# Attention keys placed by a ones-and-zeros matmul for eight of sixteen heads; query and weight work spread over four blocks

## The chip, the cores and the metric

One core of one Trainium2 chip runs the whole program. The metric is the device time of one execution in microseconds. PE is TensorE, DVE VectorE, ACT ScalarE, POOL GpSimd, and SP the engine that issues all DMAs here, in one queue.

## What is computed

One transformer layer on 4096 tokens of 256 channels, 16 heads of 16 channels. Keys and values come from a sequence halved by a convolution of three taps with stride 2.

```python
h = layernorm(x)
q = h @ q_w.T + q_b                      # 4096 x 256
xd = conv3_stride2(h, conv_w) + conv_b   # 2048 x 256, each channel by itself
k = xd @ k_w.T + k_b
v = xd @ v_w.T + v_b
att = softmax(q k^T / sqrt(16))          # per head, 4096 x 2048
x = x + (att v) @ out_w.T + out_b
x = x + ffn(layernorm(x))                # ternary weights 256 -> 1024 -> 256, plus rank 16
```

## The kernel before, in words

**The loop.** 32 blocks (8 chunks of 512 queries, times 4 groups of 4 heads) of 16 steps each. A step (`exponentials`, `score_tile`, `times_v`) takes 128 keys: PE makes four score tiles (one per head, 128 keys by 512 queries, L462), ACT turns each into exponentials (L995), and PE multiplies those by the values one step later (L481). A score tile carries its row's maximum already: keys have rows of minus one, queries rows with the maximum in two parts. So the maxima of a block must be known before its first step. They are made a block ahead by `max_scores`: 32 units a block, each two matmuls (L441) into one of two wide buffers and one reduction by DVE (L751); `combine_max`, POOL's `split_max`, PE's `place_max` (L452), a copy by ACT (L983) and four small DMAs (L1382) put the maxima into the queries' rows. Block 0's 32 units, and six of block 1, run before the loop.

**Layout.** Score matmuls run on float32r operands in two parts: a rounded half and the rest. A head's 16 channels stand three times in one 64-row half of the partitions (`K_PART` 0, 1, 0), so keys and queries must be moved from 16 rows a head to that layout. Before, this goes through DRAM: `split` makes the two halves, `store_parts` (L1343) stores them and waits until they have landed, and six loads (L1353) bring them back in place.

**Before the loop.** The sequence comes in four slices of 1024 tokens (512 keys): layer norm by ACT and POOL, transposes on PE (L386) copied out by ACT (L942), the convolution on DVE (L720, L725), keys (L396) and values (L410) on PE. `keys_of_slice` on SP makes for each slice two round trips through DRAM, one for each 128 channels, eight in all, with one pair of buffers for each half of the channels; the first queries go the same way in between. `place_max(0)` stands behind all of them in SP's queue.

**Work beside the loop.** An order written out by hand says what else each step does. `query_at` gives the queries of pairs 1 to 15 (512 queries by 128 channels each, four float32 matmuls, L422) to every second step of blocks 0 and 1. `segments` gives 24 pieces that make the ternary weights of the feed-forward part: two before the loop and one a step, steps 1 to 11, in blocks 2 and 3. POOL does the ternary arithmetic (L1183 to L1194), PE turns the rows (L505, L506, L517). From block 4 on, `segments` holds the projection and feed-forward of the chunk just finished.

**Banks.** Score tiles and all such extra work share a ring of three PSUM banks, lent in a fixed order by `BankTable`; PE waits until a bank's last reader has emptied it. For a query that was ACT (L960).

```python
query_at = {(b, kt): 1 + (b * KT + kt) // 2 for b in range(2) for kt in range(1, KT, 2)
            if (b * KT + kt) // 2 + 1 < NB // 2}
```

Of the kernel before, what the change touches and what calls it, by code (L numbers as in the profile page):

```python
# [54 lines left out]
def build_layer(nc, x, q_wT, q_b, k_wT, k_b, v_wT, v_b, conv_w, conv_b, o_wT, o_b,  # L55
# [32 lines left out]
    NF = 4  # L88
# [6 lines left out]
    with ExitStack() as ctx:  # L95
# [25 lines left out]
        with nc.sbuf_tensor("full", [P, CH], F32) as full, \  # L121
                nc.sbuf_tensor("part", [P, HALVES, CH], F32R) as part, \
                nc.sbuf_tensor("qw", [P, KC, C], F32) as qw:
            pass
# [4 lines left out]
        xds = [prep[:, i * KC * SK:(i + 1) * KC * SK].rearrange("p (k n) -> p k n", k=KC) for i in range(2)]  # L129
# [10 lines left out]
              (ring[:, 0:ST * C], ring[:, ST * C:2 * ST * C], x_slice2[:, :], x_slice3[:, :])]  # L140
        relu = sb("relu", [P, BANK])
        mrows = sb("mrows", [P, CH])
        split_full = (full[:, :], oT[:, :])
        split_parts = ([part[:, j, :] for j in range(HALVES)],
                       [mrows[:, :].bitcast(F32R), ow[:, :, :].rearrange("p k c -> p (k c)").bitcast(F32R)])
# [15 lines left out]
        kb = sb("kb", [P, KC])  # L161
        cw = sb("cw", [P, KC, 3])
# [18 lines left out]
        k_parts = nc.dram_tensor("k_parts", [HALVES, C, NK], F32).ap()  # L181
# [6 lines left out]
        s_kout = [sem(f"s_kout{i}") for i in range(2 * NSC)]  # L188
# [19 lines left out]
        s_parts = [sem(f"s_parts{i}") for i in range(2)]  # L208
# [26 lines left out]
        key_uses = [[("k", s, c) for c in range(KC)] for s in range(NSC)]  # L235
        value_uses = [[("v", s, pair) for pair in range(SK // P // 2)] for s in range(NSC)]
        prologue = [*turns[0], *turns[1], *key_uses[0], ("q", 0), *value_uses[0], *turns[2], *key_uses[1],
                    *value_uses[1], *turns[3], *key_uses[2], *key_uses[3], *value_uses[2], *value_uses[3]]
# [6 lines left out]
        STAGE_KT = (3, 5, 7, 9, 11, 15)  # L245

# [23 lines left out]
        def free_of(c, i):  # L270
# [5 lines left out]
        query_at = {(b, kt): 1 + (b * KT + kt) // 2 for b in range(2) for kt in range(1, KT, 2)  # L276
                    if (b * KT + kt) // 2 + 1 < NB // 2}
        segments = {}
        pending = [(-1, i) for i in range(WEIGHT_SEGS)]
        early_weights, pending = pending[:2], pending[2:]  # L280
        for b in range(2, NB):
            for kt in (range(1, KT - LEAD) if b < NG else STAGE_KT):
                now = []
                if kt == 3 and b % NG == 0:
# [16 lines left out]
        for i in (0, 1):  # L301
            for key in weight_uses(i):
                table.lend(key)
        table.lend(("place", 0))
# [27 lines left out]


        split_at = [{}, {}]
        for i, key in enumerate([("k", 0, 0), ("q", 0), ("k", 1, 0), ("k", 2, 0), ("k", 3, 0)] +
                                [("q", p) for p in range(1, NB // 2)]):
            split_at[0][key] = i
        for s in range(NSC):
            split_at[1]["k", s, 1] = s
        split_order = [{i: key for key, i in d.items()} for d in split_at]  # L340

        def split_engines(key):

            if key[0] == "k":
                return ("vector", "vector") if key[2] == 0 and key[1] < 2 else ("scalar", "gpsimd")
            return ("scalar", "vector") if key[1] == 0 else ("gpsimd", "gpsimd")

        def store_of(key):

            if key[0] == "k":  # L350
                return s_kout[2 * key[1] + key[2]], HALVES * 16
            return s_qout[key[1] % 2], HALVES * 16 * (key[1] // 2 + 1)
# [6 lines left out]
        def tensor(e):  # L359
# [18 lines left out]
            def turn_slice(s):  # L378
                for h in range(ST // QT):
                    e.wait_ge(s_const, 9 * 16)  # L380
                    e.wait_ge(s_xn_act, (s * ST + (h + 1) * QT) // 2)
                    e.wait_ge(s_xn_pool, (s * ST + (h + 1) * QT) // 2)
                    for k in range(KC):
                        i, bank = lend(("turn", s, h, k))
                        for j in range(QT):
                            ins = e.transpose(bank[:, j * P:(j + 1) * P],  # L386
                                              xs[s][:, h * QT + j, k * P:(k + 1) * P], ident[:, :])
                        ins.then_inc(s_filled[i], 1)

            def keys_of_slice(s):  # L390
                xd = xds[s % 2]
                e.wait_ge(s_conv, 6 * (s + 1))
                for c in range(KC):
                    i, bank = lend(("k", s, c))
                    for k in range(KC):
                        ins = e.matmul(bank, kw[:, k, c * P:(c + 1) * P], xd[:, k, :], start=(k == 0),  # L396
                                       stop=(k == KC - 1))
                    ins.then_inc(s_filled[i], 1)

            def values_of_slice(s, beside=0):  # L400
                nonlocal early
                xd = xds[s % 2]
                for pair in range(SK // P // 2):
                    i, bank = lend(("v", s, pair))
                    for j in range(2):
                        if j:
                            early = max_scores(early, early + beside)
                        o, kt = bank[:, j * C:(j + 1) * C], pair * 2 + j
                        for k in range(KC):
                            ins = e.matmul(o, xd[:, k, kt * P:(kt + 1) * P], vw[:, k, :], start=(k == 0),  # L410
                                           stop=(k == KC - 1))
                    ins.then_inc(s_filled[i], 1)
                    early = max_scores(early, early + beside)

            def queries_of(pair):
                c, hc = pair // KC, pair % KC
                i, bank = lend(("q", pair))
                if pair == 0:
                    for k in range(KC):
# [190 lines left out]
            turn_slice(0)  # L610
            turn_slice(1)
            keys_of_slice(0)
            queries_of(0)
            values_of_slice(0)
            turn_slice(2)
            keys_of_slice(1)
            values_of_slice(1)
            turn_slice(3)
            keys_of_slice(2)
            early = max_scores(early, early + 8)  # L620
            keys_of_slice(3)
            early = max_scores(early, early + 8)
            values_of_slice(2, 4)
            values_of_slice(3, 4)
            weights(0)
            weights(1)
            early = max_scores(early, 2 * (BLOCK_UNITS + PER_STEP))
            place_max(0)
            early = max_scores(early, 2 * before_loop)
# [55 lines left out]
        def vector(e):  # L685
# [19 lines left out]
            def convolve(s):  # L705
                xd = xds[s % 2]
# [4 lines left out]
                if s >= 2:  # L711
                    for pair in range(SK // P // 2):
                        i, n = USE["v", s - 2, pair]
                        e.wait_ge(s_filled[i], n + 1)
# [14 lines left out]
            def split(key):  # L729


                which = 1 if key[0] == "k" and key[2] == 1 else 0
                n = split_at[which][key]
                copier, _ = split_engines(key)
                i, k = USE[key]
                whole, parts = split_full[which], split_parts[which]
                if copier == "vector":
                    e.wait_ge(s_emptied[i], k + 1)
                    if n:
                        e.wait_ge(*store_of(split_order[which][n - 1]))  # L740
                    e.tensor_copy(parts[0], whole).then_inc(s_parts[which], 1)
                e.wait_ge(s_parts[which], 2 * n + 1)
                e.tensor_tensor(parts[1], whole, parts[0].bitcast(F32), ALU.subtract).then_inc(s_parts[which], 1)
# [47 lines left out]
            def lower_w1(f):  # L791
# [3 lines left out]
                if f == 0:  # L795
                    e.wait_ge(s_parts[0], 2 * len(split_at[0]))
                    for par in range(2):
# [737 lines left out]
```

## Time and profile before

| what | value |
|---|---|
| median of 3 runs | 1756.95 us (1755.73 to 1760.02) |
| the profiled execution | 1758.82 us, span 1756.9 us, mean granted clock 0.967 |
| PE busy | 1663.9 us, 95% |
| DVE busy | 1358.3 us, 77%, of it 1237.1 us in 1024 reductions of L751 |
| ACT busy | 1249.5 us, 71%, of it 1087.3 us in exponentials (L995) |
| POOL busy | 412.2 us, 23% |
| PEclk over 40 slices | `9858996899999999999999999999999999999998` |
| PE busy tenths over 40 slices | `4759999999999999999999999999999999999996` |

A slice is 43.9 us. The granted clock is the share of 2.4 GHz that TensorE was given: 1.00 is 2.4 GHz, 0.50 is 1.2 GHz. In the first three slices PE is not full; from the fourth on it is, and the clock is below full in some of the first eight only.

### The profile page before, as it was taken

How to read it: one execution, taken by the hardware profiler on the slowest of the kernel's cores; microseconds unless marked ns; L12 is line 12 of the kernel's file. 1: busy time of each engine (PE TensorE's matmuls, PEld its weight loads, DVE VectorE, ACT ScalarE, POOL GpSimd, SP SyncE). 2: the span in 40 equal slices, each digit the busy share in tenths (PEclk: the TensorE clock that was granted, in tenths of full speed). 3: DMA queues.
4: the chain of work that ended last, by engine and by line, in shares of the span. 5: the costliest groups of instructions: out<-in, count | busy, mean ns of one | idle time of the engine just before them, and what ended most of it. 6: DMA issues, size and time to landing. Idle time of an engine off the chain costs nothing. (4 is left out here: it accounts for less than half of the span.)

```text
span 1756.9 us, 35950 instructions
## 1 busy us (share of the span) xinstructions
PE 1663.9 (95%) x13298; PEld 703.9 (40%) x13298; DVE 1358.3 (77%) x1381; ACT 1249.5 (71%) x2308; POOL 412.2 (23%) x523
## 2 busy tenths in 40 slices
PE   4759999999999999999999999999999999999996
PEld 3323344343443444344443444344434344344435
DVE  5567776788779977898779877898789877987604
ACT  4206774778768787778768777777778777877782
POOL 6132236412300132012300231013201230013203
PEclk9858996899999999999999999999999999999998
DMA  6852120010102010010101010010101010200000
GB/s 172 148 93 78 74 76 19 13 32 2 19 2 44 2 19 2 14 32 2 20 7 38 2 20 1 24 22 2 19 14 32 2 20 2 43 2 2 2 25 12
DMA packets 35675, 50.67 MB, mean 29 GB/s; under 512 B 4852, under 2 KB 19588, under 8 KB 35476
## 3 DMA queue, kind: packets, MB, share of 16 engines
q1 hardware_dynamic: 35504, 48.37, 12.5%
q8 instruction: 109, 1.79, 0.4%
q14 instruction: 62, 0.51, 0.1%
HBM read 30.83 MB, written 16.78 MB: 27 GB/s over the span
## 5 line engine op out<-in xcount | busy, mean ns | idle before, releaser
L751 DVE TENSOR_REDUCE maxes<-wide 128x2 f32<-128x1024 f32 x1024 | 1237.1, 1224 | 269.8 <-PE wide L441 268.9
L995 ACT ACTIVATE ring<-bank 128x512 f32<-128x512 f32 x2011 | 1087.3, 596 | 272.6 <-PE bank L462 190.3
L441 PE MATMUL wide<-keys,queries 48*128 48x512 f32 x2048 | 758.8, 460 | 27.8 <-DVE maxes L751 11.9
L462 PE MATMUL bank<-queries,keys 50*128 50x512 f32 x2011 | 753.1, 452 | 12.0 <-ACT ring L995 9.0
L481 PE MATMUL bank<-ring,values 128*17 128x256 f32 (+1 forms) x7680 | 634.4, 403 | 3.6 <-ACT ring L995 2.7
L462 PEld LDWEIGHTS bank<-queries,keys 50*128 50x128 f32 x2011 | 310.9, 187 | 476.4 <-ACT ring L995 324.1
L441 PEld LDWEIGHTS wide<-keys,queries 48*128 48x128 f32 x2048 | 306.5, 189 | 50.9 <-issue 50.6
L481 PEld LDWEIGHTS bank<-ring,values 128*17 128x17 f32 x7680 | 127.5, 95 | 329.3 <-issue 238.4
L1254 POOL TENSOR_TENSOR relu<-relu 128x512 f32<-128x512 f32 x56 | 58.3, 1040 | 251.7 <-ACT relu L1049 251.4
L1176 POOL TENSOR_SCALAR mparts<-maxs 128x16 fp32r<-128x16 f32 x32 | 7.0, 218 | 415.7 <-DVE maxs L759 396.0
L1258 POOL TENSOR_TENSOR hidden<-relu,hidden 128x512 fp32r<-128x512 f32 x56 | 71.8, 1283 | 4.7
L570 PE MATMUL bank<-hidden,w 128*128 128x512 f32 x240 | 64.8, 408 | 0.0
L1049 ACT ACTIVATE relu<-bank 128x512 f32<-128x512 f32 x56 | 33.4, 597 | 41.5 <-PE bank L561 41.5
L1222 POOL TENSOR_TENSOR x<-x,ob_all 128x1024 f32<-128x1024 f32 x8 | 19.0, 2372 | 158.5 <-DMA x<-x 158.5
L570 PEld LDWEIGHTS bank<-hidden,w 128*128 128x128 f32 x240 | 42.9, 188 | 17.1 <-ACT ring L995 5.1
L1127 POOL TENSOR_SCALAR rstd<-meanvar 128x2 f32<-128x2 f32 (+1 forms) x20 | 5.0, 252 | 157.5 <-DVE meanvar L698 152.8
L561 PE MATMUL bank<-xT_hi,w_hi 128*128 128x512 f32 x116 | 41.9, 443 | 0.0
L1245 POOL TENSOR_SCALAR xT_hi<-attnT 128x512 fp32r<-128x512 f32 x14 | 8.6, 617 | 132.4 <-ACT attnT L1022 132.4
L561 PE MATMUL bank<-xT_hi,w_lo 128*128 128x512 f32 x116 | 36.4, 395 | 0.0
L561 PE MATMUL bank<-xT_lo,w_hi 128*128 128x512 f32 x116 | 36.3, 393 | 0.0
L983 ACT COPY mrows<-bank 128x512 f32<-128x512 f32 x32 | 19.0, 593 | 24.0 <-PE bank L452 24.0
L1256 POOL TENSOR_SCALAR hidden<-relu 128x512 fp32r<-128x512 f32 x56 | 34.6, 618 | 4.9
(132 smaller groups left out, 910.2 us busy)
## 6 DMA issues: line engine op xcount, KB each, us to landing
queries<-q_parts SPq DMA_DIRECT2D x96, 128.0 KB, 4.2
q_parts<-part SPq DMA_DIRECT2D x32, 256.0 KB, 2.0
keys<-k_parts SPq DMA_DIRECT2D x48, 128.0 KB, 4.6
x<-x SPq DMA_DIRECT2D x8, 512.0 KB, 5.9
out<-x SPq DMA_DIRECT2D x16, 256.0 KB, 2.2
ring<-x SPq DMA_DIRECT2D x2, 1024.0 KB, 6.8
x_slice<-x SPq DMA_DIRECT2D x2, 1024.0 KB, 11.3
k_parts<-part SPq DMA_DIRECT2D x8, 256.0 KB, 5.5
```

What stands on the lines that cost most here:

```text
L441: ins = e.matmul(bank[:, half * BANK:(half + 1) * BANK], queries[rows, b % SLOTS, gp, q * P:(q + 1) * P], keys[rows, b % NG * GP + gp, at ...
L462: e.matmul(bank, keys[rows, b % NG * GP + g // 2, kt * P:(kt + 1) * P], queries[rows, b % SLOTS, g // 2, :]).then_inc(s_score, 1)
L481: ins = e.matmul(pv_bank[32 * g:32 * g + VW, cols], values[:, kt, b % NG * G + g, :], probs[(G * step + g) % RING][:, cols], start=(kt == ...
L561: ins = e.matmul(bank, w[:, k, at], xT[:, k, :], start=(n == 0 and k == 0), stop=(n == 2 and k == KC - 1))
L570: ins = e.matmul(banks[i], w2[:, f, k * P:(k + 1) * P], hidden[:, j, f, :], start=(f == 0 and j == 0), stop=(f == FT - 1 and j == HALVES - 1))
L751: e.tensor_reduce(maxes[:, b % 2, q, 2 * gp:2 * gp + 2, at], wide[n % 2][:, :].rearrange("p (j n) -> p j n", j=2), AX_X, ALU.max) \
L983: e.copy(mrows[:, :], bank).then_inc(s_emptied[i], 1)
L995: e.activation(probs[n % RING], banks[USE["s", n][0]], ACT.Exp).then_inc(s_exp, 1)
L1049: e.activation(relu[:, :], bank, ACT.Relu).then_inc(s_emptied[i], 1)
L1254: e.tensor_tensor(buf, buf, buf, ALU.mult).then_inc(s_hidden, 1)
L1256: e.tensor_scalar(hidden[:, 0, f, :], buf, 1.0, 1.0, ALU.mult, ALU.mult).then_inc(s_hidden, 1)
L1258: e.tensor_tensor(hidden[:, 1, f, :], buf, hidden[:, 0, f, :].bitcast(F32), ALU.subtract) \
```

## The change

**Keys.** The key channels fall into two halves of 128. For the first (heads 0 to 7, used by blocks 0 and 1 of each chunk) the two rounded parts stay on the chip (`kpart`). `place_keys` multiplies them on PE by `sel`, a matrix of ones and zeros, into the placed layout, four banks of two float32r matmuls for each slice, and ACT copies these out with a bias that writes the rows of minus one. For the second half (blocks 2 and 3) the way through DRAM stays; those four round trips now follow the queries in SP's queue. `max_scores` waits for placed keys in blocks 0 and 1 and for the loads in blocks 2 and 3.

**Convolution.** Slices 2 and 3 move from DVE to ACT (`scale_taps`, six operations a slice) and POOL (`add_taps`, four).

**Order.** The first queries are made directly after slice 0 is turned; units of maxima are mixed with the turning of slices 2 and 3, the keys, their placement and the values, two units at a time; values of slice 3 follow `place_max(0)`.

**Queries.** The first rounded part is written by ACT straight from PSUM (`round_queries`), the second by DVE (`lower_queries`), which empties the bank now; the scale is put into the weights once.

**Spread.** Queries at steps 1, 4, 7 and 10 of blocks 0 to 3; weight pieces at steps 0, 3, 5, 8, 11 and 14 of the same blocks, none before the loop.

```diff
-        query_at = {(b, kt): 1 + (b * KT + kt) // 2 for b in range(2) for kt in range(1, KT, 2)
-                    if (b * KT + kt) // 2 + 1 < NB // 2}
+        QUERY_KT = (1, 4, 7, 10)
+        WEIGHT_KT = (0, 3, 5, 8, 11, 14)
+        query_at = {(p // len(QUERY_KT), QUERY_KT[p % len(QUERY_KT)]): p + 1 for p in range(NB // 2 - 1)}
...
-        early_weights, pending = pending[:2], pending[2:]
-        for b in range(2, NB):
-            for kt in (range(1, KT - LEAD) if b < NG else STAGE_KT):
+        for b in range(NB):
+            for kt in (WEIGHT_KT if b < NG else STAGE_KT):
...
+            def place_keys(s):
+                emptied(("k", s, 0))
+                e.wait_ge(s_sel, len(K_PART))
+                for hp in range(HC):
+                    i, bank = lend(("sel", s, hp))
+                    for j in range(HALVES):
+                        ins = e.matmul(bank, sel[:, j, hp, :], kpart[:, j, :], start=(j == 0), stop=(j == HALVES - 1))
+                    ins.then_inc(s_filled[i], 1)
...
-                        if b == 0:
-                            e.wait_ge(s_kin[at], 12 * 16)
+                        if b < NG and (b == 0 or q == 0):
+                            if b < NG // KC:
+                                emptied(("sel", at, b * GP + gp))
+                            else:
+                                e.wait_ge(s_kin[at], 6 * 16)
...
+            turn_half(0, 0)
+            turn_half(0, 1)
+            queries_of(0)
+            turn_half(1, 0)
+            turn_half(1, 1)
+            keys_of(0, 0)
+            keys_of(0, 1)
+            place_keys(0)
+            for h in range(2):
+                turn_half(2, h)
+                early = max_scores(early, early + 4)
+            for c in range(KC):
+                keys_of(1, c)
+                early = max_scores(early, early + 4)
+            place_keys(1)
+            for h in range(2):
+                turn_half(3, h)
+                early = max_scores(early, early + 4)
+            for c in range(KC):
+                keys_of(2, c)
+                early = max_scores(early, early + 4)
+            place_keys(2)
+            for c in range(KC):
+                keys_of(3, c)
+                early = max_scores(early, early + 4)
+            place_keys(3)
+            for s in range(2):
+                for pair in range(2):
+                    values_of(s, pair)
+                    early = max_scores(early, early + 4)
+            early = max_scores(early, 2 * BLOCK_UNITS)
+            for pair in range(2):
+                values_of(2, pair)
+            early = max_scores(early, early + 4)
             place_max(0)
+            for pair in range(2):
+                values_of(3, pair)
             early = max_scores(early, 2 * before_loop)
...
+            def lower_queries(pair):
+                i, k = USE["q", pair]
+                hc = pair % KC
+                parts = query_parts(pair)
+                e.wait_ge(s_qhalf, pair + 1)
+                e.scalar_tensor_tensor(out=parts[1], in0=banks[i], scalar=qbs[:, hc:hc + 1],
+                                       in1=parts[0].bitcast(F32), op0=ALU.add, op1=ALU.subtract) \
+                    .then_inc(s_emptied[i], 1)
...
+            lower_queries(0)
             convolve(0)
-            split(("k", 0, 0))
             stats_of_slice(3)
+            lower_keys(0)
             convolve(1)
...
+            reduce_max(0, 6)
+            lower_keys(1)
+            reduce_max(6, 14)
+            lower_keys(2)
+            reduce_max(14, 18)
+            lower_keys(3)
+            reduce_max(18, BLOCK_UNITS)
...
-            keys_of_slice(0)
             store_queries(0)
             load_queries(0)
-            keys_of_slice(1)
-            keys_of_slice(2)
-            keys_of_slice(3)
+            for s in range(NSC):
+                keys_of_slice(s)
```

## Rows read from the trace of the kernel before

**Rows 1.** Timeline of SP's queue before the loop: start, duration, line, operation, count.

```profile
33.27 2.67 SPq L1353 DMA_DIRECT2D keys<-k_parts  x6
...
105.58 3.10 SPq L1353 DMA_DIRECT2D keys<-k_parts  x6
...
128.71 2.47 SPq L1382 DMA_DIRECT2D queries<-mrows  x4
```

**Rows 2.** Timeline of PE before the loop; idle time before and its releaser in brackets.

```profile
62.74 0.73 PE L441 MATMUL wide<-keys,queries 48*128 48x512 f32 x4
...
126.98 1.09 PE L452 MATMUL bank<-ident,mparts 128*128 128x128 f32 x4 [1.02 <-POOL mparts L1179]
...
132.33 0.79 PE L462 MATMUL bank<-queries,keys 50*128 50x512 f32 x1 [0.20 <-DMA queries<-mrows]
```

**Rows 3.** Timeline of ACT, the copy of a block's sums, blocks 0 to 3.

```profile
195.06 0.59 ACT L1004 COPY oT<-bank 128x512 f32<-128x512 f32 x1
249.21 0.59 ACT L1004 COPY oT<-bank 128x512 f32<-128x512 f32 x1
316.51 0.59 ACT L1004 COPY oT<-bank 128x512 f32<-128x512 f32 x1
367.15 0.58 ACT L1004 COPY oT<-bank 128x512 f32<-128x512 f32 x1
```

**Rows 4.** Timeline of PE in blocks 1 to 3.

```profile
201.48 0.66 PE L490 MATMUL bank<-ident,oT 128*128 128x128 f32 x4
...
204.51 1.98 PE L422 MATMUL bank<-xnT,qw 128*128 128x512 f32 x4
...
211.33 1.98 PE L422 MATMUL bank<-xnT,qw 128*128 128x512 f32 x4
...
264.11 0.48 PE L505 MATMUL bank<-ident,prep 128*128 128x128 f32 x2
...
265.76 0.63 PE L481 MATMUL bank<-ring,values 128*17 128x256 f32 x8
...
269.61 0.46 PE L505 MATMUL bank<-ident,prep 128*128 128x128 f32 x2 [1.32 <-ACT ring L995]
...
294.42 1.05 PE L481 MATMUL bank<-ring,values 128*17 128x256 f32 x8
...
340.67 1.09 PE L517 MATMUL bank<-ident,prep 128*128 128x128 f32 x4 [1.97 <-POOL prep L1191]
```

**Rows 5.** Busy time in two stretches: PE, PEld, DVE, ACT, POOL, then PEclk, DMA, GB/s.

```profile
72.00:76.00 4.00, 1.81 (x8) 0.89 (x6) 3.01 (x3) 0.00 (x0) 0.00 (x0) 0.79 1.05 139
276.00:280.00 4.00, 4.00 (x18) 1.94 (x18) 1.14 (x6) 0.59 (x2) 3.57 (x6) 0.50 0.00 0
```

**Rows 6.** Timeline of POOL in block 2, first operation of two weight pieces.

```profile
269.60 0.93 POOL L1183 TENSOR_SCALAR prep<-prep,wstats 128x256 f32<-128x256 f32 x1
...
275.09 0.93 POOL L1183 TENSOR_SCALAR prep<-prep,wstats 128x256 f32<-128x256 f32 x1
```

**Rows 7.** Timeline of ACT before the loop: the first keys.

```profile
28.80 0.67 ACT L955 ACTIVATE full<-bank,kb 128x512 f32<-128x512 f32 x1
```

**Rows 8.** Timeline of DVE before the loop.

```profile
29.97 0.69 DVE L743 TENSOR_TENSOR part<-full,part 128x512 fp32r<-128x512 f32 x1
...
115.89 9.13 DVE L751 TENSOR_REDUCE maxes<-wide 128x2 f32<-128x1024 f32 x8
```

**Rows 9.** Timeline of PE: turning, keys, values of a slice; a float32r pair in block 5.

```profile
21.35 1.94 PE L386 MATMUL bank<-ident,ring 128*128 128x128 f32 x8 [3.51 <-ACT ring L934]
...
43.34 3.75 PE L396 MATMUL bank<-prep,kv_w 128*128 128x512 f32 x8
46.92 3.62 PE L410 MATMUL bank<-kv_w,prep 128*128 128x256 f32 x16
...
426.61 0.73 PE L561 MATMUL bank<-xT_hi,w_hi 128*128 128x512 f32 x2
```

**Rows 10.** Timeline of POOL before the loop: a subtraction of 512 columns.

```profile
31.00 1.28 POOL L1158 TENSOR_TENSOR ow<-oT,mrows 128x512 fp32r<-128x512 f32 x1 [1.94 <-ACT mrows L966]
```

More of the change, by code:

```diff
@@ L87, in build_layer @@
     HN = HT * P
-    NF = 4
+    HC = HP // KC
     AHEAD = 3
@@ L120, in build_layer @@
         w1_hi = sb("w1_hi", [P, KC, F], F32R)
-        with nc.sbuf_tensor("full", [P, CH], F32) as full, \
-                nc.sbuf_tensor("part", [P, HALVES, CH], F32R) as part, \
-                nc.sbuf_tensor("qw", [P, KC, C], F32) as qw:
+        with nc.sbuf_tensor("sel", [P, HALVES, HC, P], F32R) as sel, \
+                nc.sbuf_tensor("kpart", [P, HALVES, CH], F32R) as kpart:
             pass
@@ L207, in build_layer @@
         s_conv = sem("s_conv")
-        s_parts = [sem(f"s_parts{i}") for i in range(2)]
+        s_taps = sem("s_taps")
+        s_conv_pool = sem("s_conv_pool")
+        s_sel = sem("s_sel")
+        s_minus_col = sem("s_minus_col")
+        s_khalf = sem("s_khalf")
+        s_kparts = sem("s_kparts")
+        s_qhalf = sem("s_qhalf")
         s_values = sem("s_values")
@@ L331, in build_layer, with query_parts, tap_buf, stored @@
         USE = table.at
[L334 to L352, printed above, removed]
+        def query_parts(pair):
+            return [queries[:, SLOTS - 1, j, :] if pair == 0 else xT_lo[:, j, :] for j in range(HALVES)]
+        def tap_buf(s, k, i):
+            return probs[4 * (s - 2) + 2 * k + i // 2]
+        def stored(pair):
+            return s_qout[pair % 2], HALVES * 16 * (pair // 2 + 1)
         def norm_group(c, h):
@@ L390, in keys_of_slice @@
[L390 to L396, printed above, removed]
-                                       stop=(k == KC - 1))
[L398 to L413, printed above, removed]
@@ new lines, in turn_half @@
+            def turn_half(s, h):
+                e.wait_ge(s_const, 9 * 16)
+                e.wait_ge(s_xn_act, (s * ST + (h + 1) * QT) // 2)
+                e.wait_ge(s_xn_pool, (s * ST + (h + 1) * QT) // 2)
+                for k in range(KC):
+                    i, bank = lend(("turn", s, h, k))
+                    for j in range(QT):
+                        ins = e.transpose(bank[:, j * P:(j + 1) * P], xs[s][:, h * QT + j, k * P:(k + 1) * P],
+                                          ident[:, :])
+                    ins.then_inc(s_filled[i], 1)
@@ new lines, in keys_of @@
+            def keys_of(s, c):
+                if s < 2:
+                    e.wait_ge(s_conv, 6 * (s + 1))
+                else:
+                    e.wait_ge(s_conv_pool, 2 * KC * (s - 1))
+                i, bank = lend(("k", s, c))
+                for k in range(KC):
+                    ins = e.matmul(bank, kw[:, k, c * P:(c + 1) * P], xds[s][:, k, :], start=(k == 0),
+                                   stop=(k == KC - 1))
+                ins.then_inc(s_filled[i], 1)
+            def place_keys(s):
[5 more added lines that the diff above has]
+                        ins = e.matmul(bank, sel[:, j, hp, :], kpart[:, j, :], start=(j == 0), stop=(j == HALVES - 1))
+                    ins.then_inc(s_filled[i], 1)
@@ L415, in queries_of, with values_of @@
+            def values_of(s, pair):
+                i, bank = lend(("v", s, pair))
+                for j in range(2):
+                    o, kt = bank[:, j * C:(j + 1) * C], pair * 2 + j
+                    for k in range(KC):
+                        ins = e.matmul(o, xds[s][:, k, kt * P:(kt + 1) * P], vw[:, k, :], start=(k == 0),
+                                       stop=(k == KC - 1))
+                ins.then_inc(s_filled[i], 1)
             def queries_of(pair):
@@ L727, in convolve, with lower_keys @@
                         done += 1
[L729 to L743, printed above, removed]
+            def lower_keys(s):
+                i, k = USE["k", s, 0]
+                e.wait_ge(s_khalf, s + 1)
+                e.scalar_tensor_tensor(out=kpart[:, 1, :], in0=banks[i], scalar=kb[:, 0:1],
+                                       in1=kpart[:, 0, :].bitcast(F32), op0=ALU.add, op1=ALU.subtract) \
+                    .then_inc(s_emptied[i], 1)
[6 more added lines that the diff above has]
+                                       in1=parts[0].bitcast(F32), op0=ALU.add, op1=ALU.subtract) \
+                    .then_inc(s_emptied[i], 1)
             def reduce_max(first, end):
@@ L942, in turn_slice, with scale_taps @@
                         e.copy(xnT[:, k, at:at + BANK], bank).then_inc(s_emptied[i], 1)
-            def split(key):
-                which = 1 if key[0] == "k" and key[2] == 1 else 0
-                n = split_at[which][key]
-                copier, _ = split_engines(key)
-                i, bank = filled(key)
-                whole, parts = split_full[which], split_parts[which]
-                if n:
-                    e.wait_ge(s_parts[which], 2 * n)
-                if key[0] == "k":
-                    e.activation(whole, bank, ACT.Identity, bias=kb[:, key[2]:key[2] + 1], scale=1.0) \
-                        .then_inc(s_emptied[i], 1)
-                else:
-                    hc = key[1] % KC
-                    e.wait_ge(s_qbs, 1)
-                    e.activation(whole, bank, ACT.Identity, bias=qbs[:, hc:hc + 1], scale=SCALE) \
-                        .then_inc(s_emptied[i], 1)
-                if copier == "scalar":
-                    e.wait_ge(s_emptied[i], USE[key][1] + 1)
-                    if n:
-                        e.wait_ge(*store_of(split_order[which][n - 1]))
-                    e.copy(parts[0], whole).then_inc(s_parts[which], 1)
+            def scale_taps(s):
+                for k in range(KC):
+                    for h in range(ST // QT):
+                        i, n = USE["turn", s, h, k]
+                        e.wait_ge(s_emptied[i], n + 1)
+                    tap = [xnT[:, k, s * SC + i:s * SC + i + 2 * SK - 1:2] for i in range(3)]
+                    e.activation(xds[s][:, k, :], tap[1], ACT.Identity, bias=cb[:, k:k + 1], scale=cw[:, k, 1:2])                         .then_inc(s_taps, 1)
+                    for i in (0, 2):
+                        e.activation(tap_buf(s, k, i), tap[i], ACT.Identity, bias=0.0, scale=cw[:, k, i:i + 1])                             .then_inc(s_taps, 1)
@@ new lines, in round_keys, with copy_keys @@
+            def round_keys(s):
+                i, bank = filled(("k", s, 0))
+                e.activation(kpart[:, 0, :], bank, ACT.Identity, bias=kb[:, 0:1], scale=1.0).then_inc(s_khalf, 1)
+            def copy_keys(s):
+                i, bank = filled(("k", s, 1))
+                if s:
+                    e.wait_ge(s_kparts, 2 * s)
+                e.activation(oT[:, :], bank, ACT.Identity, bias=kb[:, 1:2], scale=1.0).then_inc(s_emptied[i], 1)
+                e.wait_ge(s_emptied[i], USE["k", s, 1][1] + 1)
+                if s:
+                    e.wait_ge(s_kout[s - 1], HALVES * 16)
+                e.copy(kparts1[0], oT[:, :]).then_inc(s_kparts, 1)
@@ new lines, in place_keys, with round_queries @@
+            def place_keys(s):
+                for hp in range(HC):
+                    i, bank = filled(("sel", s, hp))
+                    e.wait_ge(s_minus_col, 2)
+                    e.activation(keys[:, hp, s * SK:(s + 1) * SK], bank, ACT.Identity, bias=minus[:, 0:1], scale=1.0) \
+                        .then_inc(s_emptied[i], 1)
+            def round_queries(pair):
+                i, bank = filled(("q", pair))
+                hc = pair % KC
+                e.wait_ge(s_qbs, 1)
+                if pair > 1:
+                    e.wait_ge(*stored(pair - 1))
+                e.activation(query_parts(pair)[0], bank, ACT.Identity, bias=qbs[:, hc:hc + 1], scale=1.0) \
+                    .then_inc(s_qhalf, 1)
@@ L1028, in turn_attn @@
                     e.wait_ge(s_filled[i], k + 1)
+                else:
+                    for par in range(2):
+                        e.wait_ge(s_qout[par], HALVES * 16 * (NB // 4))
                 turn(("ta", c, h), h)
@@ L1293, in gpsimd @@
             normalise_slice(2)
-            split(("k", 0, 1))
             norm_of_slice(3)
             normalise_slice(3)
+            lower_keys(0)
+            add_taps(2)
+            lower_keys(1)
+            add_taps(3)
+            lower_keys(2)
+            lower_keys(3)
             add_value_bias(0)
-            split(("k", 1, 1))
             add_value_bias(1)
-            for s in (2, 3):
-                split(("k", s, 0))
-                split(("k", s, 1))
+            split_max(0)
             add_value_bias(2)
             add_value_bias(3)
-            weights(0)
-            weights(1)
-            split_max(0)
             for step in range(STEPS):
@@ L1335, in load_slice @@
                 e.dma_start(xs[s], x[s * SC:(s + 1) * SC, :].rearrange("(t p) c -> p t c", p=P)).then_inc(s_x[s], 16)
-            def store_parts(key, dst):
-                which = 1 if key[0] == "k" and key[2] == 1 else 0
-                n = split_at[which][key]
-                landed, total = store_of(key)
-                for j in range(HALVES):
-                    e.wait_ge(s_parts[which], 2 * n + j + 1)
-                    e.dma_start(dst[j], split_parts[which][j].bitcast(F32)).then_inc(landed, 16)
-                e.wait_ge(landed, total)
@@ L1357, in store_queries @@
[L1357 to L1361 removed]
+                for j in range(HALVES):
+                    e.wait_ge(s_kparts, 2 * s + j + 1)
+                    e.dma_start(k_parts[j, :, cols], kparts1[j].bitcast(F32)).then_inc(s_kout[s], 16)
+                e.wait_ge(s_kout[s], HALVES * 16)
@@ L1473, in sync @@
                 store(LAST, h)
-            for s in range(2 * NSC):
+            for s in range(NSC):
                 e.wait_ge(s_kout[s], HALVES * 16)
```

193 lines of the change are left out of this document (84 added, 109 removed).

## The prediction

> **What bounds the kernel now.** I read the time in three parts: up to the first score tile, blocks 0 to 3, and the rest. The rest runs the same instructions in the same order in both kernels, so only the first two can change.
>
> *Before the loop.* I read SP's queue first. Eight round trips of keys through DRAM follow one another, first loads at 33.27, last at 105.58, seven intervals of 10.3 us with the queries' trip among them [rows 1]. PE's first unit of maxima starts at 62.74; the place step, with 32 units done, at 126.98; the first score tile at 132.33 [rows 2]. DVE needs 1.14 us a unit when fed [rows 8], 36.5 us for 32; it was fed over 64 us. So DMA latency in one queue bounds this part.
>
> *Blocks 0 to 3.* The copy of a block's sums comes one step, 2.4 us, into the next block. So block 4 starts at 364.75, and blocks 0 to 3 took 60.3, 54.15, 67.3 and 50.64 us, 232.4 together [rows 2, 3]. PE is full there at 2.4 GHz. From query to query are two steps, 6.82 us; less 1.98 for the query, a step is 2.42 [rows 4]. A block is 16 x 2.42 + two sets of four transposes at 0.66 = 40.0. A query adds 1.98, a weight piece with matmuls 1.65 (264.11 to 265.76), a turning of the second weights 0.66 [rows 4]. Without a wait and at full clock the four blocks need 160.0 + 15 x 1.98 + 8 x 1.65 + 4 x 0.66 = 205.5.
>
> The excess is 26.9 us: 4.5 in block 0 (starts at 1.2 GHz), 0.3 in block 1, 14.1 in block 2 and 8.0 in block 3. The cause in blocks 2 and 3 is POOL. It needs 5.49 us for a piece [rows 6], PE only 2.42 + 1.65 = 4.07 for a step with one. PE waits 1.32 us in block 2 and 1.97 in block 3 [rows 4]; behind these waits the clock falls to 0.50 although PE is busy 4.00 of 4 us [rows 5], and eight value matmuls take 1.05 instead of 0.63 [rows 4]. Most of the excess is the lower clock, not the waits themselves.
>
> **Part 1: up to the first score tile.** Keys of slice 0 were copied at 28.80 [rows 7]; the same ACT normalisation stands ahead of them, and DVE's new work (0.69 for the query part, about 1 for small set-up) comes ahead of the convolution, so I keep 29. Rounding 0.67, DVE's lower half 0.69 [rows 8], then the placement: PE 2 matmuls of 0.37 a bank [rows 9], four ACT copies of 0.67. Block 0's banks are there at 32, all at 34.5. The queries, stored from 21, need one round trip of at most 10.3 us: 31.5 and hidden. First unit at 34 instead of 62.74.
>
> PE's list from there to the place step: four half turns at 1.94, 7.8; keys of three slices at 3.75, 11.3; 24 placing matmuls at 0.37, 8.8; values of three slices at 3.62, 10.9 [rows 9]; 34 units at 0.73 for two, 12.4 [rows 2]. Sum 51.2, end 85.2. DVE's list starts at 35 after its second convolution: 32 x 1.14 + 3 x 0.69 = 38.6, end 74. So PE becomes the longer of the two; the handovers come on top. I run the order through: PE waits some 2 us for ACT at the second slice's placement (there ACT has four copies, six taps and a normalisation queued), 0.7 at the fourth, because its copy waits until the third slice's store has landed, and 4 x (1.14 - 0.37) = 3.1 for DVE at units 28 to 31, where nothing else is mixed in. Place step at 91; from it to the first score were 5.35 us [rows 2], with the values of slice 3 (3.62) beside it. **Loop start 96.5.**
>
> Operations that the trace does not show. Taps on ACT: 0.67, as a copy with a bias [rows 7], up to twice that for the strided read; the upper end adds 4 us to PE's wait on slice 2 and hides the rest. I take 0.67, the same engine and size. POOL's adds: 1.28 [rows 10] to twice that; four a slice, done before PE wants them at the one, 5 us late for one slice at the other; I take 1.28. The placing matmul cannot cost less than half of 0.37, so the sum could fall by 4. Four stores and loads stay on SP: the last trip begins near 68, when POOL's lower half is ready, ends near 78, and the place step's DMAs are wanted at 92. With that cover gone by 10 us, it would set the start. These loads are first used by block 2's units, late in block 0. POOL's ternary work ahead of the first `split_max` goes away; the first three loads of weight rows now stand in SP's queue behind the place step's DMAs, and the first piece that turns such rows comes at step 5, so some 14 us of steps hide them.
>
> **Part 2: blocks 0 to 3.** PE's work is the same. The least distance of two weight pieces is two steps and a query, 2 x 2.42 + 1.98 + 1.65 = 8.5 against POOL's 5.49, so both waits go, and with them what set off the lower clock. ACT and POOL have slack there; DVE gets 15 x 0.69, 10 us in some 208, with 32 x 1.14 = 36.5 used of each 40.
>
> A new wait: a query's bank is now emptied by ACT and then DVE, 0.67 + 0.69 after PE's last matmul, where it was 0.67. PE comes back to that bank after a value group and two score tiles, about 1.8 us on. Behind it on PE stand the score tiles, and ACT waits for those. From below this costs 0. Above, DVE has one unit of 1.14 in hand, 1.2 a query, 18 together. The weight pieces' bank already goes ACT, then DVE, and no wait stands behind those before POOL's [rows 4], so I take 0.2 each: **3 us**. A second one is the clock. Whether the loop starts at 2.4 GHz is open: units 28 to 31 leave PE idle two thirds of the time, and in 72 to 76 the clock fell with PE busy 1.81 of 4 [rows 5]. If it does not recover, block 0's old 4.5 us stay.
> The Trainium skill, TensorE: Matmul & The Clock Gate, Part 1, says the clock is low by default and that activity releases it. By that rule the values just behind would lift it and nothing be lost; the trace of block 2, full at 0.50, does not bear that out for the loop's own mix, and by it the start would be 101.
>
> **The sum.** Block 4 starts at 96.5 + 205.5 + 3 = 305.0 instead of 364.75: 59.7 us less. The profiled execution took 1758.82 (span 1756.9 and 1.9 around it), the median of the runs is 1.87 below it; from the median, 1756.95 - 59.7 = **1697**.
>
> **Rivals.**
> - *The loop keeps its low clock* (some other wait sets it off, since 1 to 2 us sufficed): excess 26.9 stays, loop start as forecast. Gain 35.8, 1721. For it: once low, it stayed low for a gap-free stretch [rows 5]. Against: block 1 ran seven queries with 0.3 excess.
> - *The clock falls before the loop.* PE's list at 1.05/0.63 of its time is 85.5 instead of 51.2, start 131; block 0 loses 4.5, the rest is as forecast. Gain 21, 1736. Against: PE's list is nearly dense, while before it had long idle stretches.
> - *A transfer still bounds.* The last key trips end 10 us later than the place step wants: 1707.
> - *Slower: the query's bank.* Each query stalls PE long enough to drop the clock, until the next query three steps on: 7.26 x 0.67 + 1.98 x 0.67 = 6.2 us, fifteen times 93. Net 33 slower, 1790. It decides from ten of fifteen on. For it: 1.32 us sufficed in block 2. Against: the weight pieces' bank.
>  The Trainium skill, TensorE: Matmul & The Clock Gate, "A second HAM failure mode: psum-queue depth-cycling", describes short idles between matmul groups that cycle through banks as enough to make the clock swing; no run here shows it without a wait of 1 us or more.
>
> **How the numbers follow.** Forecast 0.63, low clock in the loop 0.20, before the loop 0.08, transfer 0.05, slower 0.04. Low end: DVE's list alone, 74 + 0.2 + 5.35 = 79.6, and no query cost give 1677; I take 1680. High end: the first rival's 1721 with its query cost, 1724. That leaves out 0.12 of rivals and some of the forecast's own edges. 0.3% (5 us) is about what a measurement of this kernel can tell from no change. Faster: all but the last rival and a remainder, 0.95; same 0.01; slower 0.04.
>
> **What would show it.** First unit of maxima near 34, place step near 91, first score tile near 96; no wait on loads of keys ahead of it; PE's busy share before the loop near full and its clock at 1.00. Copies of sums 50 to 53 us apart in blocks 0 to 3, with no wait of 1 us on POOL. Blocks 4 on unchanged. A start after 105, a 0.50 stretch in blocks 0 to 3, or score tiles that wait on DVE's lower query part would prove the step wrong.

## The result and the profile after

| | before | after |
|---|---|---|
| median (range) | 1757.78 us (1755.73 to 1760.02) | 1717.14 us (1714.91 to 1721.85) |
| ratio, 95% interval | | 0.9772 (0.9745 to 0.9799) |
| profiled execution, span | 1758.82, 1756.9 us | 1714.91, 1713.1 us |
| mean granted clock | 0.967 | 0.986 |
| first unit, place step, first score tile | 62.74, 126.98, 132.33 | 32.47, 87.07, 94.49 |
| blocks 0, 1, 2, 3 | 60.3, 54.2, 67.3, 50.6 | 63.1, 60.4, 55.4, 47.7 |
| block 4 starts | 364.75 | 321.1 |

The change is 40.6 us faster, forecast were 59.7. The profiled spans differ by 43.8 us and block 4 starts 43.65 us earlier, so all of it lies ahead of block 4. The start gave 37.8 us, blocks 0 to 3 only 5.8. (The profiled execution of the changed kernel is the fastest of its four, so the spans differ by more than the medians.)

Timeline of PE in the changed kernel, the rows that answer to [rows 2] and [rows 4]; in brackets idle time before, and what ended it:

```profile
32.47 0.73 PE L445 MATMUL wide<-keys,queries 48*128 48x512 f32 x4
...
80.34 6.13 PE L411 MATMUL bank<-kv_w,x_slice 128*128 128x256 f32 x16
...
87.07 0.66 PE L456 MATMUL bank<-ident,mparts 128*128 128x128 f32 x4
...
94.49 0.40 PE L466 MATMUL bank<-queries,keys 50*128 50x512 f32 x1
...
118.65 0.46 PE L509 MATMUL bank<-ident,prep 128*128 128x128 f32 x2 [0.93 <-ACT ring L1038]
...
205.87 0.80 PE L445 MATMUL wide<-keys,queries 48*128 48x512 f32 x2 [2.64 <-DVE maxes L770]
...
271.58 0.80 PE L445 MATMUL wide<-keys,queries 48*128 48x512 f32 x2 [3.90 <-DVE maxes L770]
```

No row ahead of the loop waits for a load of keys. In block 1 and again in block 2 PE stands for DVE, 2.64 and 3.90 us, longer than it ever stood for POOL before (1.32 and 1.97) [rows 4]. The copies of sums that answer to [rows 3]:

```profile
160.03 0.59 ACT L1047 COPY oT<-bank 128x512 f32<-128x512 f32 x1 [0.64 <-PE bank L485]
220.39 0.59 ACT L1047 COPY oT<-bank 128x512 f32<-128x512 f32 x1
275.80 0.59 ACT L1047 COPY oT<-bank 128x512 f32<-128x512 f32 x1 [1.27 <-PE bank L485]
323.51 0.59 ACT L1047 COPY oT<-bank 128x512 f32<-128x512 f32 x1
```

The clock, with columns as in [rows 5] (the number before DMA share and GB/s is the granted clock):

```profile
76.00:80.00 4.00, 2.18 (x8) 1.06 (x8) 4.00 (x5) 0.00 (x0) 0.25 (x1) 0.80 0.07 20
...
84.00:88.00 4.00, 4.00 (x20) 2.91 (x18) 1.05 (x1) 1.41 (x3) 2.00 (x2) 0.84 0.00 0
...
92.00:96.00 4.00, 1.95 (x9) 0.92 (x9) 4.00 (x4) 0.60 (x1) 1.06 (x1) 0.94 0.38 98
96.00:100.00 4.00, 3.81 (x11) 1.44 (x11) 3.82 (x5) 1.68 (x3) 0.00 (x0) 0.50 0.00 0
...
204.00:208.00 4.00, 2.13 (x13) 0.68 (x13) 3.65 (x7) 0.60 (x1) 3.14 (x2) 0.59 0.02 4
208.00:212.00 4.00, 4.00 (x24) 1.85 (x20) 1.58 (x2) 1.68 (x4) 3.81 (x3) 0.50 0.00 0
...
268.00:272.00 4.00, 0.42 (x2) 0.45 (x4) 3.29 (x6) 0.32 (x1) 1.57 (x1) 0.70 0.02 6
```

Four falls: at units 28 to 31 (the values behind them take 6.13 instead of 3.62 us), at the start of the loop, and behind each of the two waits.

What DVE stands for is a load. `scales` of the second weight matrix (L795) waits for its rows, which SP fetches in the same step; such a load lands 3.6 us after its issue (median, profile of the changed kernel). Timelines of SP and of DVE in the changed kernel:

```profile
199.27 0.45 SPq L1459 DMA_DIRECT2D prep<-w_proj  x1
...
262.63 2.41 SPq L1434 DMA_DIRECT2D queries<-mrows  x4
265.08 0.40 SPq L1459 DMA_DIRECT2D prep<-w_proj  x1
```

```profile
202.94 1.22 DVE L795 TENSOR_REDUCE wstats<-prep 128x1 f32<-128x1024 f32 x1 [1.54 <-DMA prep<-w_proj]
...
268.64 1.22 DVE L795 TENSOR_REDUCE wstats<-prep 128x1 f32<-128x1024 f32 x1 [3.09 <-DMA prep<-w_proj]
```

The first load stands in SP's queue behind the store of step 10's query, the second behind the place step's four DMAs of step 13. Before, SP's queue had neither ahead of it there, and the second load went out 3.6 us ahead of DVE's reduction, which did not wait (timelines of SP and DVE before):

```profile
327.78 0.33 SPq L1407 DMA_DIRECT2D prep<-w_proj  x1
```

```profile
331.42 1.21 DVE L776 TENSOR_REDUCE wstats<-prep 128x1 f32<-128x1024 f32 x1
```

### The profile page after: what moved, and what is told of

It reads as the page before. It is cut to its first block and busy times, and to the rows that moved or that the text cites. A ratio compares the mean times of both kernels' runs of the same rounds, so it can differ in the third digit from the quotient of the medians.

```text
span 1713.1 us, 35991 instructions
## 1 busy us (share of the span) xinstructions
PE 1647.3 (96%) x13330; PEld 696.8 (41%) x13330; DVE 1360.0 (79%) x1387; ACT 1265.8 (74%) x2333; POOL 393.3 (23%) x503
## 5 line engine op out<-in xcount | busy, mean ns | idle before, releaser
L445 PE MATMUL wide<-keys,queries 48*128 48x512 f32 x2048 | 748.0, 452 | 13.4 <-DVE maxes L770 12.9
L445 PEld LDWEIGHTS wide<-keys,queries 48*128 48x128 f32 x2048 | 302.8, 186 | 34.0 <-issue 33.3
L423 PE MATMUL bank<-xnT,qw 128*128 128x512 f32 x64 | 33.4, 647 | 0.0
```

The lines of the kernel that those rows point to most:

```text
L445: ins = e.matmul(bank[:, half * BANK:(half + 1) * BANK], queries[rows, b % SLOTS, gp, q * P:(q + 1) * P], keys[rows, b % NG * GP + gp, at ...
```

## The experiments

Every edit is on the changed kernel, unless another is named. Times are medians; ratios are to the kernel before, run on the same chip, with their 95% interval.

**e1: the two loads earlier.**

```diff
-                elif i >= 2 + FT and (i - 2 - FT) % 7 == 0:
-                    c = (i - 2 - FT) // 7
+                if i + 1 in (2 + FT, 2 + FT + 7):
+                    c = (i + 1 - 2 - FT) // 7
```

> The two loads of the second weight matrix are issued one weight piece earlier in SP's queue (three steps), nothing else changes. Theory A (the changed kernel's lost time in blocks 1 and 2 is DVE standing in its queue for these loads, PE waiting for DVE's maxima 2.64 and 3.90 us, and the low clock behind it): both waits are gone, block 1 falls from 60.4 to 54.5-55.5 and block 2 from 55.4 to 49.5-50.5, no 0.50 clock between 200 and 280; about 1706, 11 us less than the changed kernel. Theory B (the queries' bank, held until DVE has read it, or the denser mix itself lets the clock fall): blocks 1 and 2 stay within 2 us of 60.4 and 55.4, about 1717.

1713.01 us (1704.57 to 1714.54), ratio 0.9735 (0.9707 to 0.9762). DVE's wait for the load is gone, and PE's two waits fall to 1.00 and 0.71 us (timeline of PE); what is left is DVE's own 1.7 us for the scales.

```profile
207.26 0.50 PE L445 MATMUL wide<-keys,queries 48*128 48x512 f32 x2 [1.00 <-DVE maxes L770]
...
272.91 0.51 PE L445 MATMUL wide<-keys,queries 48*128 48x512 f32 x2 [0.71 <-DVE maxes L770]
```

Block 2 took 50.9 us, 0.4 over theory A's range; block 1 took 61.8, as theory B had it. The stretches of e1 show why: the clock fell behind the wait of 1.00 us, was still low at 220, and stayed up behind that of 0.71.

```profile
204.00:208.00 4.00, 3.00 (x27) 1.03 (x25) 3.90 (x8) 2.62 (x5) 2.28 (x4) 0.96 0.00 0
208.00:212.00 4.00, 4.00 (x25) 1.51 (x24) 2.60 (x3) 2.27 (x4) 3.84 (x3) 0.50 0.01 4
220.00:224.00 4.00, 4.00 (x24) 1.27 (x16) 3.09 (x3) 2.55 (x5) 0.74 (x1) 0.50 0.00 0
272.00:276.00 4.00, 2.90 (x19) 1.06 (x19) 4.00 (x4) 2.58 (x6) 3.82 (x3) 1.00 0.00 0
```

Of its four executions three took 1713.0 to 1714.5 at a mean clock of 0.985 to 0.987, one 1704.57 at 0.993. So the same program has two outcomes 8.4 us apart.

**e2: values of slice 2 among the units.**

```diff
-            for s in range(2):
+            for s in range(3):
                 for pair in range(2):
                     values_of(s, pair)
                     early = max_scores(early, early + 4)
-            early = max_scores(early, 2 * BLOCK_UNITS)
-            for pair in range(2):
-                values_of(2, pair)
             early = max_scores(early, early + 4)
```

> Values of slice 2 are mixed among units 24 to 31 on PE instead of standing behind them. Theory A (units 28 to 31 alone leave PE idle, drop the clock, and stretch the values of slice 2 to 6.13 us): the place step moves from 87.1 to about 83, the loop starts at 90-91 instead of 94.5, and if the clock stays up through the DMA wait of the place step block 0 takes 59 instead of 63; 1709-1713 in all. Theory B (the clock falls anyway while PE waits for the place step's DMAs): only the 4 us of the place step, block 0 stays at 63, about 1713.

1720.12 us, ratio 0.9778 (0.9758 to 0.9798): no gain that these runs show. The low clock at 80 is gone, the one at 96 is not, and block 0 took 63.1 as before (stretches of e2):

```profile
80.00:84.00 4.00, 4.00 (x19) 2.61 (x19) 3.42 (x3) 0.91 (x2) 0.12 (x1) 1.00 0.00 0
...
96.00:100.00 4.00, 3.69 (x11) 1.14 (x9) 3.73 (x4) 1.68 (x3) 0.00 (x0) 0.50 0.00 0
```

The place step came at 87.5, because a low clock at 24 to 32 cost some 3 us in this profiled execution. (e1 has the changed kernel's order there and had that low clock too; its place step came at 90.1, the changed kernel's at 87.1.) Against e1 the edit gives 2.6. For block 0 that is theory B. The time was 7 us over what either theory had. The two late loads are still in e2; behind them blocks 1 and 3 took 63.9 and 50.2 in this profiled execution, against 60.4 and 47.7 in the changed kernel, as the low clock lasted longer (in block 1 to about 225, against 215).

**e3: both.** The two diffs above together.

> Both edits together. Theory A, their causes being apart: the gains add, 1698-1703. Theory B (the clock ties them together, a low stretch moves elsewhere): less than the sum by 3 us or more.

1703.78 us (1701.25 to 1703.99), ratio 0.9689 (0.9673 to 0.9704): 13 us under the changed kernel, more than e1's 4 and e2's nothing add up to. The time is 0.8 over theory A's range, but the gains did not add as it had it. The wait of 1.00 us is there as in e1, but here the clock stayed up (timeline of PE, then stretches of e3), and block 1 took 54.8:

```profile
203.20 0.51 PE L445 MATMUL wide<-keys,queries 48*128 48x512 f32 x2 [1.00 <-DVE maxes L767]
```

```profile
200.00:204.00 4.00, 3.00 (x28) 1.10 (x32) 3.90 (x8) 2.62 (x6) 2.34 (x4) 1.00 0.00 0
204.00:208.00 4.00, 4.00 (x40) 1.58 (x32) 3.45 (x4) 3.23 (x7) 3.80 (x3) 1.00 0.02 5
```

The copies of sums (timeline of ACT):

```profile
159.00 0.59 ACT L1044 COPY oT<-bank 128x512 f32<-128x512 f32 x1 [0.64 <-PE bank L485]
213.82 0.59 ACT L1044 COPY oT<-bank 128x512 f32<-128x512 f32 x1
264.74 0.59 ACT L1044 COPY oT<-bank 128x512 f32<-128x512 f32 x1 [0.42 <-PE bank L485]
312.26 0.58 ACT L1044 COPY oT<-bank 128x512 f32<-128x512 f32 x1
```

Blocks 0 to 3 took 63.1, 54.8, 50.9 and 47.5, 216.3 in all. The prediction's prices give 54.5 for block 0 and for block 1 (40.0, four queries, four weight pieces), 49.2 for block 2 (four queries, two turnings) and 47.3 for block 3 (three queries, two turnings). So with the loads on time and the clock up, blocks 1 to 3 come within 0.3, 1.7 and 0.2 us of them. That e2's edit is what kept the clock up in block 1 is not shown: e1's fastest execution, 1704.57, is as short without it.

**e4 and e5: the old spread under the new start.** e4 puts queries in blocks 0 and 1 and weight pieces in steps 1 to 12 of blocks 2 and 3. e5 has two pieces in block 1, so that POOL keeps its lead, and the rest in steps 1 to 11. The diff is e5's; e4 has `range(2, NB)` and `range(1, KT - LEAD + 1)` there.

```diff
+        query_at = {(b, kt): 1 + (b * KT + kt) // 2 for b in range(2) for kt in range(1, KT, 2)
+                    if (b * KT + kt) // 2 + 1 < NB // 2}
...
-        for b in range(NB):
-            for kt in (WEIGHT_KT if b < NG else STAGE_KT):
+        for b in range(1, NB):
+            for kt in ((4, 6) if b == 1 else range(1, KT - LEAD) if b < NG else STAGE_KT):
```

> The changed kernel's start with the queries in blocks 0 and 1 and the 24 weight pieces in steps 1 to 12 of blocks 2 and 3, as before. Theory A (the spread removes POOL's 5.49 us a piece as the bound, but gets two late loads and a cold start in return): blocks 0 to 3 take about 232 instead of 226.6, block 2 near 67 with the clock at 0.50, 1722-1725. Theory B (the prediction's: the spread is worth some 24 us less): as the changed kernel's blocks already took 226.6, that would need 250 here, 1740.

> As e4, but the two first weight pieces stand in steps 4 and 6 of block 1, so that POOL has its lead of two pieces when block 2 begins, as it had before. Theory A (e4's 5.29 us wait and 64 us at 0.50 came from the lost lead alone): block 2 falls from 87.3 to the 67.3 of the kernel before, blocks 0 to 3 to about 233, 1722-1725. Theory B (one piece a step is enough by itself to keep the clock low for most of block 2): block 2 stays above 75, above 1730.

e4: 1742.16 us, ratio 0.9912 (0.9896 to 0.9927). e5: 1725.6 us, ratio 0.9820 (0.9794 to 0.9846). First turned weight row, timelines of POOL and PE in e4, then of PE in e5:

```profile
227.99 0.94 POOL L1252 TENSOR_SCALAR prep<-prep,wstats 128x256 f32<-128x256 f32 x1
...
229.03 0.77 PE L510 MATMUL bank<-ident,prep 128*128 128x128 f32 x2 [5.29 <-issue]
```

```profile
233.69 0.46 PE L510 MATMUL bank<-ident,prep 128*128 128x128 f32 x2 [1.27 <-ACT ring L1039]
```

e4 hit theory B's number for another reason: without a lead POOL makes PE wait 5.29 us (the bracket names no releaser, but POOL's first piece ends at 228.93, 0.1 us ahead of PE's row), and the clock stays at 0.50 until 292; block 2 took 87.3. e5 is the closest undoing: block 2 took 69.9, 67.3 before, and the time is 0.6 over theory A's. So the spread as it was made is worth 1725.6 - 1717.1 = 8.5 us; the two ratios, 0.9820 and 0.9772 with their intervals, leave some 7 us of doubt either way.

**e6 and e7: the start of the loop.** e6 is e3 with two units after each pair of slice 3's values, e7 also moves the second weight piece by a step; e9 is e7 again.

```diff
             for pair in range(2):
                 values_of(3, pair)
+                early = max_scores(early, early + 4)
...
-        WEIGHT_KT = (0, 3, 5, 8, 11, 14)
+        WEIGHT_KT = (0, 2, 5, 8, 11, 14)
```

> e3 with the values of slice 3 mixed among the units behind the place step, two units after each pair, so that PE has less idle time while the place step's DMAs are under way. Theory A (the low clock of 95 to 106 in e3 comes from that idle time): block 0 falls from 63.1 to 58-59, 1699-1700. Theory B (PE's wait for the first score tile itself drops it, whatever stands before): block 0 stays at 63, 1703-1704.

> e6 with the second weight piece at step 2 instead of step 3 of each of the first four blocks. Theory A (PE's 0.91 us wait at the first turned weight row is POOL's two ternary pieces begun too late): that wait is gone, block 0 about 1 us shorter than in e6. Theory B (that wait is DMA or bank): unchanged.

> e7 once more, as the fastest of the versions so far, with five rounds: Theory A (its three remaining waits of about 1 us for DVE sometimes drop the clock): runs between 1702 and 1711, mean clocks from 0.993 down to 0.987, longer where the clock is lower. Theory B (e7 is steady): all runs within 2 us of 1703.

e6: 1707.34 us (1701.06 to 1711.64), ratio 0.9696 (0.9668 to 0.9724). e7: 1703.27, 0.9688 (0.9673 to 0.9702); e9: 1703.18, 0.9693 (0.9675 to 0.9712). The low clock at the loop's start stays: in e6 PE was busy 2.88 of 4 us just ahead of it (stretches of e6, then a row of its timeline of PE).

```profile
92.00:96.00 4.00, 2.88 (x13) 1.27 (x12) 3.77 (x4) 2.27 (x4) 1.17 (x1) 0.90 0.34 98
96.00:100.00 4.00, 3.98 (x13) 1.55 (x12) 3.61 (x5) 1.74 (x4) 0.00 (x0) 0.50 0.00 0
...
120.00:124.00 4.00, 4.00 (x26) 1.49 (x18) 1.65 (x2) 1.61 (x4) 3.65 (x5) 0.50 0.15 33
...
164.00:168.00 4.00, 4.00 (x18) 1.53 (x11) 1.80 (x5) 2.44 (x5) 3.43 (x5) 0.64 0.12 33
```

```profile
117.78 0.46 PE L509 MATMUL bank<-ident,prep 128*128 128x128 f32 x2 [0.90 <-ACT ring L1036]
```

So theory A of e6 fell. PE does units at DVE's pace there; whether that is what drops the clock no run shows. Block 0 took 70.2 us in e6's profiled execution, the slowest of its four, which neither theory had: the clock fell once more, to 0.50 from 120 to 132, behind the wait of 0.90 us at the first turned weight row. The same wait, 0.93 in the changed kernel and 0.91 in e3, dropped nothing there. In e7 it is gone, as its theory A said; block 0 took 62.5, but e6's extra fall hides the 1 us that this was to save. The executions of e9 lie between 1701.94 and 1706.51, clocks 0.993 to 0.990, nearer to steady than to spread. e3 and e7 are the fastest versions here, 3.1% under the kernel before, and these runs do not tell them apart.

**e8: the transfer's wait put back.**

```diff
                             if b < NG // KC:
                                 emptied(("sel", at, b * GP + gp))
+                                if b == 0:
+                                    e.wait_ge(s_kin[at], 6 * 16)
```

> The changed kernel, with one wait put back: block 0's units of maxima wait for their slice's round trip through DRAM (of the half of the channels that still takes it) as well as for the placed keys. Theory A (the start is shorter because no unit waits for a transfer; with the wait back the transfers bound it again, through one trip a slice instead of two): first unit 13 us later, at about 45, loop start 105-110, 1727-1733. Theory B (the start is bound by PE's and DVE's lists, transfers have slack after the first slice): the first unit still waits until 45, but most of it is won back, loop start below 100, within 5 us of the changed kernel.

1756.77 us, ratio 0.9990 (0.9973 to 1.0007). Both theories were too small: this one wait takes the whole gain back. Timeline of PE, and a stretch of e8:

```profile
46.81 1.22 PE L447 MATMUL wide<-keys,queries 48*128 48x512 f32 x4 [14.19 <-DMA keys<-k_parts]
...
70.75 1.22 PE L447 MATMUL wide<-keys,queries 48*128 48x512 f32 x4 [9.12 <-DMA keys<-k_parts]
...
94.01 1.22 PE L447 MATMUL wide<-keys,queries 48*128 48x512 f32 x4 [7.65 <-DMA keys<-k_parts]
...
112.77 1.22 PE L447 MATMUL wide<-keys,queries 48*128 48x512 f32 x4 [3.70 <-DMA keys<-k_parts]
```

```profile
40.00:44.00 4.00, 0.00 (x0) 0.00 (x0) 0.00 (x0) 0.00 (x0) 0.00 (x0) 0.50 1.08 149
```

The four waits make 34.7 us of the 44 by which the loop starts later (138.54). The next slice's keys stand behind the waiting units in PE's order, so their trip cannot begin earlier and the four trips follow one another, though only half of the channels take them; PE comes back at 0.50 each time (four matmuls take 1.22 us, not the 0.73 of the first unit in the changed kernel). e8 is not the old start: its order is the new one, so its 44 us do not measure what the placement alone gives. No run takes the placement, the new order, the convolution on ACT and POOL and the queries' direct rounding apart; what each gives of the 37.8 us stays open.

## Why the prediction was right or wrong

**The start: right, its number in part by errors that offset.** Forecast 96.5, measured 94.49. First unit 32.47 against 34. PE's list was the longer one, with DVE 0.24 to 2.40 us idle between pairs of units. The place step came at 87.07 against 91. Eight placing matmuls took 2.25 to 2.41 us, 0.28 to 0.30 each, where 0.37 was taken: 2 us over three slices. A half turn took 1.09 to 1.14 us where 1.94 was taken from [rows 9]: 3 us over four of them; the kernel before turns a whole slice, sixteen transposes, in 2.00 elsewhere (first row below). The low clock behind units 28 to 31 took 2.5 of this back. From the place step to the first score tile came 7.42 us, not 5.35: PE waits 1.18 and 0.63 us for DVE at units that stand between (second row, of the changed kernel; both from timelines of PE).

```profile
50.38 2.00 PE L386 MATMUL bank<-ident,x_slice 128*128 128x128 f32 x16
```

```profile
93.03 0.50 PE L445 MATMUL wide<-keys,queries 48*128 48x512 f32 x2 [1.18 <-DVE maxes L770]
```

The first tap of three took 0.86 us, the others 0.71, against 0.67; POOL's four adds 5.37 against 5.1. e8 shows that a start whose units wait for transfers is no shorter than the old one. The trips that are left had 17 us to spare: the last loads were out at 71.0, the place step's DMAs at 88.4.

**POOL's waits: right.** No turned weight row waits, but for 0.93 us at the first one; e7 shows that to be POOL's late start.

**"So both waits go, and with them what set off the lower clock": wrong.** This is the failed step. It checked POOL's pace for the new distances and not what the new steps put ahead of the two loads in SP's queue, and it priced DVE's part of a weight piece at nothing. Two waits of 2.64 and 3.90 us took the place of 1.32 and 1.97, and the clock fell behind both. Block 1 came 5.9 us over its 54.5, block 2 6.2 over its 49.2. e1 takes the load's wait away, which brings block 2 down; e3 shows block 1 at its forecast too when the clock also stays up. By the prediction's own sign, a 0.50 stretch in blocks 0 to 3, the step is wrong. DVE's part could be seen in the kernel before: behind the reduction at 331.42 PE waited for DVE there too, for 0.71 us (timeline of PE).

```profile
334.35 0.51 PE L441 MATMUL wide<-keys,queries 48*128 48x512 f32 x2 [0.71 <-DVE maxes L751]
```

The first rival had the mechanism in general words, "some other wait sets it off", and its time, 1721, was nearer than the forecast.

**The clock at the loop's start: wrong.** 4.5 us were taken as gone, though the prediction called this open; the clock is low from 95 to 106 as it was before. Block 0 took 63.1 against 54.5; besides the clock stands two units more than a block has (the order runs ahead here), the 0.93 us wait, and waits for DVE in the first steps. e2 and e6 were two attempts to keep the clock up and failed; what would do it stays open. The clock did rise behind the dense values, 0.84 at 84 to 88; from 92 to 96 PE was busy 1.95 of 4 us, and from 96 on it was at 0.50. The Trainium skill, TensorE: Matmul & The Clock Gate, Part 1, says that activity releases the clock. The rise at 84 to 88 agrees with that; the reading that nothing would then be lost did not hold.

**The query's bank: the price was too high.** 3 us were taken. PE shows two short waits at score tiles in blocks 0 to 3, 0.30 and 0.19 us, both released by ACT and none by DVE's lower part, and block 3 with three queries is 0.4 us over its sum. The slower rival needed stalls that did not come.

**The sum.** Start 2 us better, blocks 226.6 instead of 208.5, 18 worse (8.6, 5.9, 6.2 and 0.4 over the four blocks, less the 3 for the queries' bank): 59.7 + 2 - 18 = 43.7, as measured by block 4's start. The forecast of 1697 was 20 us low; the range held only because it reached to the first rival.

## What to carry to other kernels

When work moves to other steps, list for each queue what now stands ahead of each load that an in-order engine waits for, also the loads that the change does not touch. A wait in PE's order costs more than its length where the next transfer's input is made behind it (e8) and, in some executions, where the clock falls behind it (e1). A load whose buffer is free early should be issued then, not in the step that uses it.

## What the runs showed that was not expected

A wait of 1.00 us at the same place dropped the clock to 0.50 for some 17 us in e1's profiled execution and not at all in e3's; e1's four executions split 1704.6 against 1713 to 1714.5. Which it will be could not be told from what PE did just before (3.00 busy of 4 us in both). Nor does gap-free work of the loop's mix lift it at once: 17 us in e1, some 64 in e4. And a wait of 1 us is not needed: in e6 the clock fell behind 0.90 us, and again at about 163.5 with no wait on PE's rows, PE having been busy 4.00 of 4 us in every stretch from 120 to 164. The prediction's remark that no run shows such a swing without a wait of 1 us or more does not hold for e6.
